# Sums of squares of the keys in four column groups of the TensorE array in turn, each tile's sum in a partition of its own group

**Trace summary.** How to read it: one execution, slowest core, us unless ns; L and a number is a source line. 1 busy time by engine, 2 the same in 40 slices (tenths; PEclk the granted TensorE clock), 3 DMA queues, 4 the chain that set the end, 5 groups by cost and what they waited for, 6 DMA issues and landing times. The chain is left out here.

```text
span 2442.5 us, 48513 instructions
## 1 busy us (share of the span) xinstructions
PE 2373.2 (97%) x18380; PEld 1729.7 (71%) x18380; DVE 1959.3 (80%) x2666; ACT 1276.3 (52%) x2066; POOL 1576.5 (65%) x1056
## 2 busy tenths in 40 slices
PE   7989999999999999999999999999999798999999
PEld 4567887778887788877878778887788444455555
DVE  6758878887888788888878888888878746898898
ACT  6845445554555444555445554455445435655664
POOL 0128887888878788788877788877778300533353
PEclk9989999999999999999999999999999898999999
DMA  6510000000100001000000000100001442221211
GB/s 217 181 51 27 26 25 26 25 28 18 33 26 22 28 26 31 20 25 27 25 24 28 25 24 26 33 25 10 12 25 57 122 159 79 87 78 60 78 44 45
DMA packets 101143, 117.71 MB, mean 48 GB/s; under 512 B 8238, under 2 KB 70830, under 8 KB 100910
## 3 DMA queue, kind: packets, MB, share of 16 engines
q1 hardware_dynamic: 98894, 107.25, 13.8%
q0 software_dynamic: 2016, 7.34, 1.1%
HBM read 96.74 MB, written 17.83 MB: 47 GB/s over the span
## 5 line engine op out<-in xcount | busy, mean ns | idle before, releaser
L177 POOL TENSOR_TENSOR p_l<-S,p_h 128x1792 f16<-128x1792 f32 x126 | 422.6, 3354 | 261.5 <-ACT p_h L470 261.5
L578 DVE SCALAR_TENSOR_TENSOR S<-pS,rk,mask 128x256 f32<-128x256 f32 x832 | 358.9, 477 | 121.7 <-PE pS L260 109.8
L260 PE MATMUL p_acc<-w_l,ctx_h 128*128 128x256 f16 (+1 forms) x1664 | 454.5, 273 | 0.0
L260 PE MATMUL p_acc<-w_h,ctx_h 128*128 128x256 f16 (+1 forms) x1664 | 454.5, 273 | 0.0
L260 PE MATMUL p_acc<-w_h,ctx_l 128*128 128x256 f16 (+1 forms) x1664 | 454.3, 273 | 0.0
L588 DVE TENSOR_REDUCE mx<-S 128x256 f32<-128x3328 f32 x64 | 382.0, 5969 | 2.2
L260 PE MATMUL p_acc<-ctx_h,w_h 128*128 128x400 f16 (+1 forms) x1024 | 341.3, 333 | 3.5 <-PEq L819 3.5
L260 PE MATMUL p_acc<-ctx_l,w_h 128*128 128x400 f16 (+1 forms) x1024 | 341.3, 333 | 0.0
L260 PE MATMUL p_acc<-ctx_h,w_l 128*128 128x400 f16 (+1 forms) x1024 | 340.5, 332 | 0.0
L452 ACT ACTIVATE v_h<-p_acc 128x512 f16<-128x512 f32 (+1 forms) x224 | 126.8, 566 | 383.9 <-PE p_acc L260 383.9
L680 POOL TENSOR_TENSOR sq_l<-sq_f,sq_h 128x400 f16<-128x400 f32 (+1 forms) x256 | 242.8, 948 | 70.8 <-ACT sq_h L444 70.8
(11 more groups left out here) (276 smaller groups left out, 5556.5 us busy)
## 6 DMA issues: line engine op xcount, KB each, us to landing
ctx_p<-ctxT_dram SPq DMA_DIRECT2D x42, 458.0 KB, 3.5
s_wst<-winG_dram SPq DMA_DIRECT2D x8, 1536.0 KB, 6.4
q_wst<-wqT_dram SPq DMA_DIRECT2D x8, 1024.0 KB, 7.0
o_scratch<-o_st SPq DMA_DIRECT2D x32, 256.0 KB, 2.4
s_wst<-winG_dram SPq DMA_DIRECT2D x8, 1024.0 KB, 5.5
m_wost<-woutG_dram SPq DMA_DIRECT2D x8, 1024.0 KB, 5.4
qh<-q_hi_scratch SPq DMA_DIRECT2D x64, 64.0 KB, 1.9
ql<-q_lo_scratch SPq DMA_DIRECT2D x64, 64.0 KB, 2.0
```

Source lines behind the costliest of these rows:

```text
L177: eng.tensor_tensor(p_l[:, s % 2, t0:t1, :], S[:, s % 2, t0:t1, :], p_h[:, s % 2, t0:t1, :], ALU.subtract).then_inc(pl_ok, 1)
L260: mm = pe.matmul(out, x, y, start=first and j == 0, stop=final and j == 2)
L578: ins = dve.scalar_tensor_tensor(out=S[:, s % 2, t, :].rearrange("p (r q) -> p r q", r=REP), in0=bank[:, t % 2, :].rearrange("p (r q) -> p ...
```

**Starting point.**

| what | value |
|---|---|
| median of the runs | 2443.7 us |
| profiled execution, its time | 2444.17 us |
| profiled execution, its span | 2442.5 us |
| mean granted TensorE clock | 0.988 |
| TensorE matmul (PE) busy | 2373.2 us, 97%, 18380 instructions |
| TensorE weight load (PEld) busy | 1729.7 us, 71% |
| VectorE (DVE) busy | 1959.3 us, 80% |
| GpSimd (POOL) busy | 1576.5 us, 65% |
| ScalarE (ACT) busy | 1276.3 us, 52% |

**Task.**

```python
def rmsnorm(x, w, eps=EPS):
    xf = x.astype(jnp.float32)
    var = jnp.mean(xf * xf, axis=-1, keepdims=True)
    return w * (xf * jax.lax.rsqrt(var + eps)).astype(x.dtype)
# batch 8, 64 queries, 1601 keys, width 512, 32 heads over 8 key heads of 128
q = (hidden_states @ q_proj_w.T).reshape(B, Q, NUM_HEADS, HEAD_DIM).transpose(0, 2, 1, 3)
k = (cross_attention_states @ k_proj_w.T).reshape(B, KV, NUM_KV_HEADS, HEAD_DIM).transpose(0, 2, 1, 3)
v = (cross_attention_states @ v_proj_w.T).reshape(B, KV, NUM_KV_HEADS, HEAD_DIM).transpose(0, 2, 1, 3)
q = rmsnorm(q, q_norm_w)
k = jnp.repeat(k, n_rep, axis=1)
v = jnp.repeat(v, n_rep, axis=1)
k = rmsnorm(k, k_norm_w)
scores = jnp.einsum('bhqd,bhkd->bhqk', q, k) * scale + attention_mask
attn = jax.nn.softmax(scores.astype(jnp.float32), axis=-1).astype(q.dtype)
out = jnp.einsum('bhqk,bhkd->bhqd', attn, v)
```

**Modification.** The weights of the sums of squares are 32 columns wide in place of 13, with the ones in column t // 4, and the output of tile t goes to the 32 partitions that begin at 32 * (t % 4). So consecutive matmuls of one part (high or low) write to the four groups of 32 partitions in turn, and the sum of tile t ends in partition 32 * (t % 4) + t // 4. All 13 high parts now come first and then all 13 low parts. The number of matmuls (26 a unit) and their moving columns (128) stay. ScalarE copies 128 partitions in place of 13, and VectorE reads the 16 wanted columns of the transposed sums through a strided pattern in place of 13 in a row.

```diff
--- before.py
+++ after.py
@@ -69,7 +69,7 @@
         sq_f = sb("sq_f", [P, KPAD], F32)
         sq_h = sb("sq_h", [P, KPAD], F16)
         sq_l = sb("sq_l", [P, KPAD], F16)
-        pick = sb("pick", [P, KT * 16], F16)
+        pick = sb("pick", [P, 4, KT * 4], F16)
         zr = sb("zr", [P, P], F32)
         v_h = sb("v_h", [P, 2, KT, 2 * HD], F16)
         v_l = sb("v_l", [P, 2, KT, 2 * HD], F16)
@@ -298,14 +298,16 @@
 
             def squares(b, s):
 
+
                 u = U * b + s
                 wait(pe, fill_hi, keys_done(b, s))
                 wait(pe, sql_ok, NCH * (u + 1))
                 wait(pe, z_ok, u)
-                for t in range(KT):
-                    one = pick[:, 16 * t:16 * t + KT]
-                    pe.matmul(pQ[0:KT, 0:P], one, sq_h[:, t * P:(t + 1) * P], start=t == 0, stop=False)
-                    mm = pe.matmul(pQ[0:KT, 0:P], one, sq_l[:, t * P:(t + 1) * P], start=False, stop=t == KT - 1)
+                for n, part in enumerate((sq_h, sq_l)):
+                    for t in range(KT):
+                        c = t % 4
+                        mm = pe.matmul(pQ[32 * c:32 * c + 32, 0:P], pick[:, t // 4, 0:32], part[:, t * P:(t + 1) * P],
+                                       start=n == 0 and t < 4, stop=n == 1 and t >= KT - 4)
                 mm.then_inc(ss_ok, 1)
 
             def turn_squares(b, s):
@@ -455,7 +457,7 @@
 
             def gather_squares(b, s):
                 wait(act, ss_ok, U * b + s + 1)
-                act.activation(zr[0:KT, :], pQ[0:KT, 0:P], ACT.Copy, scale=(S_KV * S_Q / S_SQ) ** 2).then_inc(zr_ok, 1)
+                act.activation(zr[:, :], pQ[:, 0:P], ACT.Copy, scale=(S_KV * S_Q / S_SQ) ** 2).then_inc(zr_ok, 1)
 
             def exponentials(b, s, h):
                 t0, t1 = HALF[h]
@@ -530,10 +532,10 @@
             dve.memset(k_l[:, :, KEYS:KPAD], 0.0)
             dve.memset(sq_h[:, KEYS:KPAD], 0.0)
             dve.memset(sq_l[:, KEYS:KPAD], 0.0)
-            dve.memset(pick[:, :], 0.0).then_inc(consts, 1)
+            dve.memset(pick[:, :, :], 0.0).then_inc(consts, 1)
             dve.wait_ge(consts, 1)
-            dve.memset(pick[:, 0:17 * KT - 16:17], 1.0)
-            dve.memset(zr[:, :], 0.0)
+            for j in range(4):
+                dve.memset(pick[:, j, j:j + 1], 1.0)
             dve.memset(half[:, :], -0.5)
             dve.memset(lnb[:, :], P_LN)
             dve.memset(ones_h[:, :], 1.0).then_inc(consts, 1)
@@ -565,7 +567,7 @@
             def norms(b, s):
 
                 wait(dve, zt_ok, U * b + s + 1)
-                dve.tensor_scalar(z[:, s % 2, 0:KT], pQ[:, P:P + KT], (S_KV * S_Q) ** 2 * HD * EPS, None, ALU.add).then_inc(z_ok, 1)
+                dve.tensor_scalar(z[:, s % 2, :].rearrange("p (j c) -> p c j", c=4), pQ[:, P:2 * P].rearrange("p (c x) -> p c x", c=4)[:, :, 0:4], (S_KV * S_Q) ** 2 * HD * EPS, None, ALU.add).then_inc(z_ok, 1)
 
             def evacuate(b, s, p):
                 u = U * b + s
```

**Predicted.** The prediction took TensorE's stream to bound the kernel: 64 units x 0.70 us saved = 45 us, less 2 us for engines coming into phase, giving 2401 us, range 2386 to 2424.

**Effect.**

| | before | after |
|---|---|---|
| median of the runs | 2442.11 us (4 runs, 2440.35 to 2444.08) | 2384.42 us (4 runs, 2380.99 to 2386.79) |
| span of the profiled execution | 2442.5 us | 2384.5 us |
| mean granted TensorE clock | 0.988 | 0.989 |
| TensorE matmul busy | 2373.2 us | 2313.0 us |
| start of the first unit's squares to start of the last unit's (63 units) | 145.47 to 1885.72 us | 146.24 to 1827.72 us |

A forecast was written before the change was run, and what follows sets the result against it.

The forecast's parts named there:

- The bound: Whole kernel: TensorE, busy 1395.7 of 1400 us, sets the time; what leaves its stream comes off the end.
- The step between two matmuls: Sums-of-squares matmuls in four groups: starts about 28 ns apart, 0.70 us in place of 1.40, 0.70 us saved a unit.
- the floor: Spreading behind the squares needs the reduction, so can't start before about 1000.37 us; at most 0.92 us saved.
- sign of overlap: Sixteen 64-column f32 records in alternating output halves start 55 ns apart, against some 110 ns for full-width ones.
- The discount for engines coming into phase: 2 us taken off the 45 us saving, since VectorE's 1.68 us wait for the maxima shrinks but stays.
- The rival that nothing overlaps: Weight loads wait for another group's matmul; 26 wider loads add some 10 ns each, 17 us more, 2460 us; slower: chance 0.04.

**Why the prediction was right in its mechanism and wrong in its size.**

The main cause of the measured gain is that matmuls whose outputs lie in different groups of 32 partitions run beside one another. Before, all 26 sums-of-squares matmuls of a unit went to partitions 0 to 12 and started 56 ns apart, 1.40 us from first to last; with four groups in turn they start within 0.40 us. With the changed kernel's weights and order but all outputs in one group the kernel took 2444.41 us, ratio 1.0001 (0.9992 to 1.0011) to the kernel before, against 0.9760 for the change: the gain comes from the groups, and not from the wider weights or the order of the parts. That the groups gain by running beside one another, and not by doing less, the starts show.

**The bound was right.** The prediction read from the windows view that TensorE, busy for 1395.7 of 1400 us, sets the time there, and that what is taken from its stream comes off the end. The trace after agrees. From the start of the first unit's squares to the start of the last unit's, 63 units went from 1740.2 us (145.47 to 1885.72, 27.62 each) to 1681.5 us (146.24 to 1827.72, 26.69 each), 58.8 us less, where the stretch from the transposes of the maxima to their spreading became 0.96 us shorter a unit, 63 x 0.96 = 60.5 us. The first squares start 0.8 us later than before, and behind the start of the last ones both kernels take 556.8 us: 58.8 - 0.8 = 58.0 us, the difference of the spans. With two groups in place of four, 0.66 us a unit less than before in the trace made 44 us less in the time.

**The step between two matmuls was mis-sized, and this is the step that failed.** The prediction held that issuing a weight load and a matmul would keep the starts 28 ns apart, and so forecast 0.70 us a unit. No row showed such a limit; it was an estimate without support. The rows show four starts within 0.03 us and then some 57 ns until the same groups are free again. The 26 matmuls start within 0.40 us, 16 ns a step, in place of the forecast's 28 ns and 0.70 us, so 1.00 us of TensorE's time is saved a unit, more than the floor (below) lets through. In all six kernels the length of a set follows from its fullest group:

(The kernel before, run beside the four experiments in this table, took 2444.07 us, and 2444.35 us beside the set done twice.)

| kernel | matmuls in the fullest group | first to last start | steps of the fullest group x 57 ns | transposes to spreading | median |
|---|---|---|---|---|---|
| before | 26 | 1.40 us | 1.43 us | 1.86 us | 2442.11 us |
| all in one group | 26 | 1.41 us | 1.43 us | 1.86 us | 2444.41 us |
| two groups | 14 | 0.74 us | 0.74 us | 1.20 us | 2399.83 us |
| four groups (the change) | 8 | 0.40 us | 0.40 us | 0.90 us | 2384.42 us |
| four groups, set done twice | 16 | 0.85 us | 0.86 us | 1.31 us | 2409.17 us |
| four groups, high parts alone | 4 | 0.18 us | 0.17 us | 0.90 us | 2382.69 us |

(13 tiles in turn over four groups put 4 high and 4 low parts into the first: 7 steps. In the kernel before the step is nearer 56 ns.) The set done twice tells the price apart from what the reduction hides: its second half cost 0.41 us a unit and 23 to 25 us in all, where 28 ns for each matmul would have cost 44 us.

**The floor was seen, but taken a little too high.** The prediction said that the spreading can't start before the reduction of the maxima is done, and put that at 0.92 us saved. The saving went to this floor and reached 0.96 us, because the spreading starts 0.06 us behind the reduction and not 0.10. That the kernel now stands on the floor is shown by leaving out the 13 low-part matmuls: the stretch stayed at 0.90 us, TensorE's weight load waited 0.37 us for the reduction, and the time fell by 1.7 us only, which the noise of the runs covers. 64 x 0.96 = 61 us was the most to be had here, 58 came. The two limits lie close together: by an estimate, TensorE's own stream alone would have reached the spreading 0.04 us sooner, as the spreading starts 0.15 us behind the last of the squares with two groups and 0.19 us behind it here.

**The range was drawn from the wrong term.** Its low end was the floor with a small loss, about where the time came out, while the middle hung on the 28 ns. Nothing in the trace spoke for that figure, and the row that the prediction took as its sign of overlap spoke against it. Its sixteen 64-column f32 records in alternating halves of the output are 55 ns apart only on average: they start in pairs, with some 110 ns from pair to pair. The timeline of the kernel before, cut to 2159.70 to 2159.71 us (first line) and to 2159.70 to 2159.86 us (second line), shows the first pair:

```profile
2159.71 0.32 PE L1571 MATMUL m_b<-m_E,m_dtx 128*64 128x128 f32 x1
2159.71 0.33 PE L1571 MATMUL m_b<-m_E,m_dtx 128*64 128x128 f32 x2
```

The second record starts 0.01 us behind the first or less, and each has a weight load of its own. With a row at hand in which the issue did not keep starts 28 ns apart, the floor should have been the middle.

**The discount for engines coming into phase came near in size by luck.** The prediction took off 2 us and gave as the reason that VectorE's wait of 1.68 us for the maxima would shrink but stay; that wait is 1.68 us still. The loop lost 60.5 - 58.8 = 1.7 us of what the shorter stretch promised, and nearly all of it in one unit. Of the 63 units 59 became 0.96 us shorter; this one, between the starts of its squares and the next unit's, went from 29.15 to 29.88 us, at a granted clock of 0.94 in place of 1.00 (the first row is of the kernel before, the other two of the kernel after):

```profile
core 0: us, PE busy (x) PEld busy (x) DVE busy (x) ACT busy (x) POOL busy (x), PEclk, DMA share, GB/s
1248.96:1278.11 29.15, 27.13 (x232) 21.42 (x231) 21.58 (x27) 14.07 (x21) 21.57 (x15) 1.00 0.03 8
1211.37:1241.25 29.88, 27.84 (x233) 21.32 (x233) 21.59 (x27) 14.09 (x21) 21.56 (x15) 0.94 0.03 8
1218.40:1221.40 3.00, 3.00 (x16) 2.14 (x15) 0.65 (x3) 0.00 (x0) 2.34 (x1) 0.50 0.02 5
```

For some 3.4 us of it TensorE ran at the lower of its two levels (0.50, 1.2 GHz) and got half as much done, a loss of 1.7 us, after it had stood idle for 2.04 us until VectorE was done. In the kernel before it stood idle for 2.02 us at the same place and the clock stayed at 1.00; why it fell only in the kernel after is open.

VectorE and GpSimd had room for the shorter unit. VectorE's wait for the spreading, before it subtracts the maxima from the scores, went from 40.3 us in all to 6.8. At the unit shown the subtraction used to come 0.42 us after VectorE's low part of the context was done (1000.19 + 1.15 = 1001.34 us):

```profile
1000.19 1.15 DVE L547 SCALAR_TENSOR_TENSOR ctx_l<-ctx_p,ctx_h 128x908 f16<-128x908 f32 x1
1001.76 2.02 DVE L600 TENSOR_TENSOR S<-S,pO 128x1792 f32<-128x1792 f32 x1 [0.42 <-PE pO L328]
```

In the kernel after, that low part runs until 971.26 + 1.14 = 972.40 us, the spreading is done by 971.40 + 0.43 = 971.83 us, and VectorE goes on without a wait:

```profile
971.26 1.14 DVE L549 SCALAR_TENSOR_TENSOR ctx_l<-ctx_p,ctx_h 128x908 f16<-128x908 f32 x1
972.32 2.01 DVE L602 TENSOR_TENSOR S<-S,pO 128x1792 f32<-128x1792 f32 x1
```

GpSimd's wait for ScalarE's high parts of the exponentials went from 261.5 to 210.3 us. Idle time off the path paid for the shorter unit.

**The rival that nothing overlaps was not borne out.** It had weight loads wait for the matmul that streams in another group, and 2460 us. In the trace after, 13 weight loads of 32 columns stand in a row of 0.22 us, each recorded with about 0.10 us, so the loads overlap as well, and 32 columns cost no more than 13: in one group the step was 57 ns, before it was 56. The Trainium skill, "TensorEngine Tiling (Array Packing)", section "Key Properties", says that different tiles of the array can load weights and multiply in parallel; these records agree. The Trainium skill, "TensorE: Matmul & The Clock Gate", section "The mechanism", names two cases in which a weight load is pulled ahead of matmuls in flight, where its row group does not conflict with theirs or where it goes to the background weight buffer. The row groups are the same throughout here and the loads overlap even so; no run shows which buffer they went to. The same section says that matmuls start and end strictly in program order. For the starts in different column groups (the groups of 32 output partitions) the measurement differs, and it decides: with high and low part of a tile placed one behind the other, four high parts start within 0.03 us and the low parts some 60 ns later, out of the program's order, with 2383.36 us for the kernel.

**What to carry to other kernels.**

Where matmuls with few output rows stand in a stream that sets the time, put their outputs into the four groups of 32 partitions and count the matmuls in the fullest group: that number less one, times the step within one group (57 ns here, with 128 moving columns), is the time from the first start to the last, in both orders that were run. Then look at what the set used to cover: here it filled the time of a reduction on another engine, and once the set was shorter than that (0.90 us from the transposes to the spreading), fewer matmuls were worth nothing more. Before a limit goes into a forecast, ask which row shows it; if none does, forecast from the limits that rows do show.

**What the runs showed of the hardware.**

- 26 matmuls of 128 moving columns in four groups of output partitions started 16 ns apart on average (0.40 us from first to last), each with a weight load of its own, and 57 ns apart with all in one group.
- By the records, a matmul whose group is busy does not hold up the ones behind it that go to other groups: with high and low parts in turn the starts came as four high within 0.03 us, then four low some 60 ns later.
- Weights of 32 columns in place of 13 cost nothing that the time shows (2444.41 us with one group, ratio 1.0001, 0.9992 to 1.0011, to before).
- The 16 records of 64-column f32 weights with outputs in alternating halves of the partitions start in pairs no more than 0.01 us apart, 55 ns apart on average ((1.09 - 0.27) / 15), against 0.38 - 0.27 = 0.11 us for two full-width ones: it looks as if the two halves overlapped there too, though no run took them apart.
- The granted clock can fall after TensorE stood idle and need not: after 2.04 us idle it read 0.50 for some 3.4 us in the kernel after, after 2.02 us idle at the same place in the kernel before it stayed at 1.00.
